# The experts of a graph layer: the second product with its rows stationary and the weights moving, and the queues round it reordered

## The chip, the cores and the metric

One core of one Trainium2 chip runs the whole program. The metric is the time of one execution on the device in microseconds, the median of several runs. PE is TensorE (PEld its weight loads), ACT is ScalarE, DVE is VectorE, POOL is GpSimd, SP is the engine that starts plain transfers.

## What is computed

The program is a graph layer with attention and a GRU, followed by a mixture of eight experts on 6250 rows of 256. Only the experts' part is touched. Each expert takes at most C = 977 rows (`CAP`):

```python
logits = x @ gate_w + gate_b
probs = jax.nn.softmax(logits, axis=-1)
idx = jnp.argmax(probs, axis=-1)
...
hmid = jax.nn.relu(jnp.einsum('ecd,edf->ecf', buf, w1) + b1[:, None, :])
ybuf = jnp.einsum('ecf,efd->ecd', hmid, w2) + b2[:, None, :]
...
y_tok = ybuf[idx, pos_g] * (prb * kept)[:, None]
y = jnp.nan_to_num(y, nan=0.0, posinf=10000.0, neginf=-10000.0)
```

with E = 8 experts, D = 256, F = 1024, all in float32; the result is added to the input rows.

## The kernel before

The stages before the experts (preparing, nodes, edges, GRU, routing) are the same code in both kernels. The stage `experts` loops over e = 0 to 7, with no scheduler: each engine runs the list written in its block, and semaphores hold the engines to each other.

Every product is made of three products of float32r parts (`three`): high by high, high by low and low by high. So each operand is split: ACT copies the high part, DVE or POOL subtracts to get the low part.

**First layer**, 16 steps q (8 blocks f of the hidden size by 2 halves of the rows, 512 and 466 wide), 6 matmuls each, weights `w1` stationary, rows `xT` moving, into banks 2 to 5. So PE can be four steps ahead of `relu`. ACT then runs `relu` (into one of three `hid` buffers) and `hidden_high`; DVE runs `hidden_low`. `relu(q)` waits for `hidden_low(q-3)`. In the first four steps ACT also copies a quarter of `w2_high` each, after which POOL makes `w2_low` in one subtraction of 128x2048.

**Second layer**, four steps g (2 halves of the rows by 2 blocks c of the output), 24 matmuls each: `w2` stationary, `hT` moving, 512 or 466 wide, into banks 6 and 7. The result is transposed: features are on partitions. ACT adds the bias from a column of `bT` (`y_biased`), PE transposes 128x128 blocks back (`y_transposes`, 16 an expert into bank 1), ACT multiplies by the gate (`gated`) into one of four `y` buffers, and DVE runs `finite` on two tiles of 128 rows: three comparisons into masks, three predicated copies, one add. POOL stores two tiles by an indirect transfer each (`store`). Eight tiles (`CT`) make an expert; half of the `y` transposes fall in the first layer of the next expert.

During the second layer of expert e, PE also transposes the rows of expert e + 1 (`x_transposes`, one pair a tile) into bank 0. They come from `normed` (ACT, on rows that `gather` brought), and the result is split by `x_high` (ACT) and `x_low` (DVE, one input from the bank). The transposes of tile t wait for `x_low(t-1)`. ACT copies all of `w1_high` at once between the two layers, and POOL's `first_low` then makes `w1_low`. `w1` and `w2` arrive through one buffer, `incoming`, so the transfer of `w2` waits for `w1_low` and that of the next `w1` for `w2_low`. In the profile `normed` appears as big_p<-big_p, a gather as big_p<-x_d, and both splits as w_high and w_low.

Of the kernel before, what the change touches and what calls it, by code (L numbers as in the profile page):

```python
# [1603 lines left out]
def experts(nc, s, a):  # L1604

    with ExitStack() as ctx:
        def sb(name, shape, dt=F32):
# [7 lines left out]
        G = 2 * DT  # L1615
# [12 lines left out]
        yT = sb("yT", [P, DT, EVEN])  # L1628
        bT = sb("bT", [P, NX * FT + NX * DT])
# [4 lines left out]
        y = sb("y", [P, 4, H])  # L1634
        braw = y[0:NX * FT + NX * DT, 3, 0:P]
# [6 lines left out]
        x_tr, x_ok, h_mm, h_ok, z_mm, z_ok, y_tr, y_st, y_ok = (  # L1642
            sem("x_tr6"), sem("xT_made"), sem("h_mm6"), sem("hidden_made"), sem("yT_mm"), sem("yT_made"),
            sem("y_transposed"), sem("y_stored", 2), sem("y_made"))
# [5 lines left out]
        X_BANK, Y_BANK = 0, 1  # L1650
# [4 lines left out]
        def step(q):  # L1655

            return q % FT, HALVES[q // FT]

# [4 lines left out]
        with nc.Block() as block:  # L1663
            @block.sync
            def _(sp):
                clear_spent(s, sp)
                sp.dma_start(braw[0:NX * FT, :], a.fb1.rearrange("e (k p) -> (e k) p", p=P)).then_inc(b_in, 16)
                sp.dma_start(braw[NX * FT:NX * FT + NX * DT, :], a.fb2.rearrange("e (k p) -> (e k) p", p=P)).then_inc(b_in, 16)
# [8 lines left out]
            def _(pe):  # L1677
                pe.wait_ge(b_in, 32)
                nb = NX * FT + NX * DT
                nc.tensor.transpose(s.bank[Y_BANK][:, 0:nb], braw, s.ident[0:nb, 0:nb]).then_inc(b_tr, 1)  # L1680
# [11 lines left out]

                def y_transposes(e, t):
                    rows = rows_of(t)
                    pe.wait_ge(z_ok, e * G + DT * (t // HT + 1))
                    if e * CT + t > 0:
                        pe.wait_ge(yg_ok, e * CT + t)
                    for c in range(DT):
                        last = nc.tensor.transpose(s.bank[Y_BANK][0:rows, c * P:(c + 1) * P],  # L1699
                                                   yT[:, c, t * P:t * P + rows], s.ident[:, :])  # L1700
                    last.then_inc(y_tr, 1)
# [18 lines left out]
                def second_layer(e, g, f):  # L1720
                    half, c = g // DT, g % DT
                    lo, hi = HALVES[half]
                    part = slice(c * P, (c + 1) * P)
                    return three(s.bank[6 + g % 2][:, 0:hi - lo],
                                 [((w2_high[:, f, part], w2_low[:, f, part]), (hT_high[:, f, lo:hi], hT_low[:, f, lo:hi]))],
                                 f == 0, f == FT - 1)
# [3 lines left out]
                for e in range(NX):  # L1730
                    last = e == NX - 1
                    pe.wait_ge(w1l_ok, e + 1)
                    for q in range(Q):
                        if q % FT == 0:
                            pe.wait_ge(xl_ok, CT if e == 0 else e * CT + HT * (q // FT + 1))
                        first_layer(e, q)
                        if e > 0 and q in (1, 3, 5, 7):
                            y_transposes(e - 1, HT + q // 2)
                    pe.wait_ge(w2l_ok, e + 1)
                    for g in range(G):  # L1740
                        pe.wait_ge(hl_ok, e * Q + FT * (g // DT + 1))
                        if e * G + g >= 2:
                            pe.wait_ge(z_ok, e * G + g - 1)
                        for f in range(FT):
                            end = second_layer(e, g, f)
                            if f == FT - 1:
                                end.then_inc(z_mm, 1)
                            if f in (1, 5) and not last:
                                x_transposes(e + 1, 2 * g + f // 4)
                            if f in (3, 7) and g >= DT:  # L1750
                                y_transposes(e, 2 * (g - DT) + f // 4)
# [311 lines left out]
```

## Time and profile before

| | |
|---|---|
| time of the kernel, median of 3 runs | 3320.78 us (3318.17 to 3329.28) |
| the profiled execution's own time | 3323.17 us |
| its span in the profile | 3321.5 us |
| PE busy, share of the span | 2366.5 us, 71% |
| DVE busy | 1999.1 us, 60% |
| POOL busy | 1942.1 us, 58% |
| ACT busy | 1234.1 us, 37% |
| transfer of one `w1` or `w2` (1024 KB), from issue to landing | 5.3 us |

The experts' part is the last sixth or so of the span. Times below are microseconds from the span's start. A matmul's duration includes its way through the array, so the distance between two starts says what one costs in a stream.

### The profile page before, as it was taken

The numbers are of one execution on the slowest core, as the hardware profiler recorded it, in microseconds if no ns is written. First come the engines' busy times: TensorE is split into PE (matmuls) and PEld (weight loads), VectorE is DVE, ScalarE is ACT, GpSimd is POOL, SyncE is SP. The second block draws the span as 40 slices with busy tenths as digits, with TensorE's granted clock in tenths as the row PEclk, the third lists the DMA queues.
The fourth block names the chain that finished last, engine by engine and source line by source line (L and its number), as shares of the span: only waits on it lengthen the run. The fifth ranks groups of instructions, "written<-read, shape, count | busy, mean of one in ns | idle before, by whom it ended". The sixth has DMA issues, their size and how long they took to land. (4 is left out here: it accounts for less than half of the span.)

```text
span 3321.5 us, 55696 instructions
## 1 busy us (share of the span) xinstructions
PE 2366.5 (71%) x12749; PEld 1791.9 (54%) x12750; DVE 1999.1 (60%) x4594; ACT 1234.1 (37%) x2817; POOL 1942.1 (58%) x1882
## 2 busy tenths in 40 slices
PE   2000087888645453999999999999878885788786
PEld 1000044444334333888888888888744474666565
DVE  8855666666612544666666666666567725455545
ACT  1000022222233332444444444444356632555543
POOL 1388677777777776777777777777600002334432
PEclk7555599999865656999999999999989966999898
DMA  5322156556544553555555555555644463112220
GB/s 196 114 61 61 57 185 191 183 185 189 166 119 136 169 161 113 158 156 156 158 159 156 156 161 158 156 155 162 138 107 141 138 181 64 54 47 66 63 63 18
DMA packets 439950, 436.39 MB, mean 131 GB/s; under 512 B 158736, under 2 KB 379270, under 8 KB 439593
## 3 DMA queue, kind: packets, MB, share of 16 engines
q1 hardware_dynamic: 364415, 245.84, 25.3%
q0 software_dynamic: 75456, 189.71, 20.0%
q14 instruction: 55, 0.45, 0.1%
q8 instruction: 24, 0.39, 0.0%
HBM read 303.71 MB, written 144.02 MB: 135 GB/s over the span
## 5 line engine op out<-in xcount | busy, mean ns | idle before, releaser
L523 POOL DMA_INDIRECT sorted_d<-ea,slot_i x830 | 869.1, 1047 | 277.7 <-issue 237.4
L1055 POOL DMA_INDIRECT qg<-q_tab,eb x880 | 847.4, 963 | 289.1 <-issue 230.2
L1187 DVE TENSOR_TENSOR big_s<-big_s,bank 128x257 f32 x880 | 368.8, 419 | 264.2 <-PE bank L1094 249.4
L1139 ACT ACTIVATE r_full<-hq 128x512 f32<-128x512 f32 x440 | 277.9, 632 | 606.6 <-DVE hq L1180 606.6
L1094 PE MATMUL bank<-r_full,onehots 128*128 128x257 f32 x1760 | 457.2, 382 | 1.5 <-ACT r_full L1139 1.5
L1084 PE MATMUL bank<-big_p,ohT 128*128 x1760 | 347.0, 279 | 0.0
L1081 PE MATMUL bank<-w1c_high,eaT 128*128 128x256 f32 x880 | 321.8, 366 | 0.0
L1094 PEld LDWEIGHTS bank<-r_full,onehots 128*128 128x128 f32 x1760 | 302.5, 192 | 30.9 <-ACT r_full L1139 2.2
L1180 DVE TENSOR_TENSOR hq<-bank,qg 128x512 f32<-128x512 f32 x440 | 301.4, 685 | 13.9 <-DMA qg<-q_tab,eb 8.7
L1071 PE MATMUL bank<-ident_r,onehots 128*128 128x128 f32 x880 | 247.2, 345 | 86.6 <-DVE onehots L1172 84.5
L1918 POOL DMA_INDIRECT big_p<-x_d,slot_from x64 | 66.9, 1045 | 382.9 <-POOLq L1446 363.9
L511 DVE CAST ea<-ea 128x640 fp32r<-128x640 f32 x83 | 42.1, 508 | 406.3 <-DMA ea<-in_edge_attr 387.5
L697 PE MATMUL bank<-fused_w,xnT 128*128 128x512 f32 x400 | 207.7, 667 | 85.0 <-ACT xnT L779 63.3
L687 PE MATMUL bank<-ident,xn 128*128 128x128 f32 x100 | 15.5, 279 | 335.7 <-DVE xn L872 335.7
L1082 PE MATMUL bank<-w1c_low,eaT 128*128 128x256 f32 x880 | 246.4, 280 | 0.0
L1086 PE MATMUL bank<-p,ohT 128*128 x880 | 240.8, 274 | 0.0
L1172 DVE TENSOR_TENSOR onehots<-iota_f,eb 128x256 fp32r<-128x256 f32 x440 | 183.7, 418 | 88.7 <-DMA eb<-sorted_d 83.9
L1926 POOL DMA_INDIRECT out_dram<-y,slot_to x64 | 69.6, 1087 | 274.1 <-DVE y L1888 262.3
L1072 PE MATMUL bank<-ident,eb 128*128 128x128 f32 x880 | 201.2, 280 | 0.0
L1071 PEld LDWEIGHTS bank<-ident_r,onehots 128*128 128x128 f32 x880 | 125.3, 142 | 134.8 <-ACT eaT L1134 62.5
L687 PEld LDWEIGHTS bank<-ident,xn 128*128 128x128 f32 x100 | 12.0, 144 | 337.0 <-issue 337.0
L697 PEld LDWEIGHTS bank<-fused_w,xnT 128*128 128x128 f32 x400 | 80.7, 212 | 180.2 <-issue 110.8
(327 smaller groups left out, 5380.7 us busy)
## 6 DMA issues: line engine op xcount, KB each, us to landing
eb<-sorted_d SPq DMA_DIRECT2D x110, 520.0 KB, 4.5
ea<-in_edge_attr SPq DMA_DIRECT2D x83, 320.0 KB, 3.6
gh_d<-gh SPq DMA_DIRECT2D x50, 384.0 KB
ght<-gh_d SPq DMA_DIRECT2D x50, 384.0 KB, 3.1
incoming<-in_L_ffn_w SPq DMA_DIRECT2D x16, 1024.0 KB, 5.3
qg<-q_tab,eb POOLq DMA_INDIRECT x880
sorted_d<-ea,slot_i POOLq DMA_INDIRECT x830
xt<-x_pad SPq DMA_DIRECT2D x102, 128.0 KB
```

What stands on the lines that cost most here:

```text
L523: g.indirect_dma_start(out=s.sorted_d, out_offset=OFF(ap=slot_i[:, h, j:j + 1], axis=0), in_=ea[:, h, j, :], in_offset=None).then_inc(scat ...
L697: last = nc.tensor.matmul(s.bank[bank][:, 0:right.shape[2]], xnT[:, j, c, :], right[:, c, :], start=c == 0, stop=c == 1)
L1055: g.indirect_dma_start(out=qg[:, q, j, :], out_offset=None, in_=s.q_tab, in_offset=OFF(ap=eb[:, c, n % LOAD, j, AT_DST:AT_ROW].bitcast(I32 ...
L1071: nc.tensor.transpose(bank[:, (2 + j) * P:(3 + j) * P].bitcast(F32R), onehots[:, n, j, :], ident_r[:, :])
L1081: nc.tensor.matmul(into, eaT[:, q, j, :], w1c_high[:, :], start=True, stop=False)
L1082: nc.tensor.matmul(into, eaT[:, q, j, :], w1c_low[:, :], start=False, stop=False)
L1084: nc.tensor.matmul(into, ohT[:, q, j, :], s.big_p[:, ds(block_of[j] * 2 * H + part * H, H)], start=False, stop=False)
L1086: last = nc.tensor.matmul(into, ohT[:, q, j, :], s.p3[:, ds(block_of[j] * H, H)], start=False, stop=True)
L1094: last = nc.tensor.matmul(s.bank[S_BANKS[n % 2][j]][:, 0:SW], onehots[:, n, j, :].bitcast(F32), r_full[:, n % 4, j, :], start=True, stop=True)
L1139: nc.scalar.activation(r_full[:, n % 4, :, 0:H], hq[:, n % 4, :, :], ACT.Relu).then_inc(r_ok, 1)
L1180: v.tensor_tensor(hq[:, n % 4, :, :].rearrange("p j f -> p (j f)"), s.bank[2 + b][:, :], qg[:, q, :, :].rearrange("p j f -> p (j f)"), ALU ...
L1187: v.tensor_tensor(rows, rows, s.bank[S_BANKS[n % 2][j]][:, 0:SW], ALU.add).then_inc(s_ok, 1)
```

## The change

The second layer's product is turned: for each tile t of 128 rows, the `hT` tile is stationary and `w2` (256 wide) moves, so the result has rows on partitions. That is 24 matmuls of 256 columns a tile and 192 an expert, where there were 96 of 512 or 466. `y_transposes`, `y_biased` and `yT` go; `gated` reads the bank of the product. The bias is a 25th matmul of each tile: `ones_rows` (33 rows of ones) by `b2_parts` (high part of b2 in row 0, low part in row 32, zeros between), which is made once at the start. `y` has eight buffers instead of four. Further, the order on the engines changes:

- ACT copies `w1_high` in four pieces, one in each of the first four tiles of the second layer (before: one copy between the layers). `normed` of the next expert's tiles 0 and 1 moves into steps 10 and 12 of the first layer.
- PE transposes x after 12 products of each tile.
- DVE runs `finite(e-1, 2)` and `(e-1, 3)` after steps 1 and 4 (before: 6 and 10), and `finite(e, 0)`, `(e, 1)` after tiles 4 and 6.
- POOL gathers for expert e + 2 and does it after `w2_low` and the stores (before: e + 1, ahead of `w2_low`). For expert 0 it gathers both 1 and 2 after `w2_low`.
- At the start two small transfers of b2 go ahead of the first `w1`, behind a memset on DVE.

```diff
+                def second_layer(e, t):
+                    rows, n = rows_of(t), e * CT + t
+                    tokens = slice(t * P, t * P + rows)
+                    into = y_bank(t)[0:rows, 0:H]
+                    if n >= 2:
+                        pe.wait_ge(yg_ok, n - 1)
+                    nc.tensor.matmul(into, ones_r[:, 0:rows], b2_parts[:, e * H:(e + 1) * H], start=True, stop=False)
+                    for f in range(FT):
+                        end = three(into, [((hT_high[:, f, tokens], hT_low[:, f, tokens]), (w2_high[:, f, :], w2_low[:, f, :]))],
+                                    False, f == FT - 1)
+                        if f == 3 and e < NX - 1:
+                            x_transposes(e + 1, t)
+                    end.then_inc(y_mm, 1)
...
-                        if e > 0 and q in (1, 3, 5, 7):
-                            y_transposes(e - 1, HT + q // 2)
                     pe.wait_ge(w2l_ok, e + 1)
-                    for g in range(G):
...
+                    for t in range(CT):
+                        if t % HT == 0:
+                            pe.wait_ge(hl_ok, e * Q + FT * (t // HT + 1))
+                        second_layer(e, t)
...
-                    act.wait_ge(y_tr, n + 1)
-                    if n >= 4:
-                        act.wait_ge(y_st[t // 2 % 2], 16 * (2 * (n // 4)))
-                    nc.scalar.mul(y[0:rows, t % 4, :], s.bank[Y_BANK][0:rows, 0:H],
+                    act.wait_ge(y_mm, n + 1)
+                    if e > 0:
+                        act.wait_ge(y_st[t // 2], 16 * 2 * e)
+                    nc.scalar.mul(y[0:rows, t, :], y_bank(t)[0:rows, 0:H],
...
+                        if q in (10, 12) and not last:
+                            normed(e + 1, q // 2 - 5)
                     hidden_high(e, Q - 1)
-                    if not last:
-                        act.wait_ge(w1_in, 16 * e + 32)
-                        nc.scalar.copy(w1_high[:, :, :], w1[:, :, :]).then_inc(w1h_ok, 1)
...
+                    for t in range(CT):
+                        if not last:
+                            x_high(e + 1, t)
+                            if t < 4:
+                                w1_piece(e + 1, t)
+                            if t + 2 < CT:
+                                normed(e + 1, t + 2)
+                        gated(e, t)
...
-                        if e > 0 and q in (6, 10):
-                            finite(e - 1, q // 4 + 1)
-                    for g in range(G):
+                        if e > 0 and q in (1, 4):
+                            finite(e - 1, 2 + q // 4)
+                    for t in range(CT):
                         if not last:
-                            x_low(e + 1, 2 * g)
-                            x_low(e + 1, 2 * g + 1)
-                        if g >= DT:
-                            finite(e, g - DT)
+                            x_low(e + 1, t)
+                        if t in (4, 6):
+                            finite(e, t // 2 - 2)
...
-                    if e < NX - 1:
-                        gather(e + 1)
                     g.wait_ge(w2h_ok, FT // 2 * (e + 1))
                     g.tensor_tensor(w2_low[:, :, :], w2[:, :, :], w2_high[:, :, :].bitcast(F32), ALU.subtract).then_inc(w2l_ok, 1)
-                    if e > 0:
+                    if e == 0:
+                        gather(1)
+                    else:
                         store(e - 1, 2)
                         store(e - 1, 3)
+                    if e < NX - 2:
+                        gather(e + 2)
```

On PE, the start of an expert's second layer before (the x transposes, line 1689, come after six products):

```order
L1706 MATMUL bank<-hT_high,w_high 128x512
L1707 MATMUL bank<-hT_low,w_high 128x512
L1708 MATMUL bank<-hT_high,w_low 128x512
L1689 MATMUL bank<-ident,big_p 128x128 x2
L1706 MATMUL bank<-hT_high,w_high 128x512
L1707 MATMUL bank<-hT_low,w_high 128x512
```

And of the changed kernel, the same place, from the last product of the first layer on (the bias is line 1725, the x transposes line 1698):

```order
L1707 MATMUL bank<-xT_high,w_low 128x466
L1725 MATMUL bank<-b_parts,ones_rows 128x256
L1705 MATMUL bank<-w_high,hT_high 128x256
...
L1706 MATMUL bank<-w_low,hT_high 128x256
L1707 MATMUL bank<-w_high,hT_low 128x256
L1698 MATMUL bank<-ident,big_p 128x128 x2
L1705 MATMUL bank<-w_high,hT_high 128x256
```

The transposes moved from behind 6 wide products to behind 13 narrow ones, and no transposes of y stand further down. On DVE, the first layer and what follows it before (`hidden_low` is hT_low, `finite` begins with mask and ends with the add of big_p):

```order
L1888 TENSOR_TENSOR y<-y,big_p 128x512
L1868 TENSOR_TENSOR hT_low<-hid,hT_high 128x512 x7
L1879 TENSOR_TENSOR mask<-y 128x512
...
L1888 TENSOR_TENSOR y<-y,big_p 128x512
L1868 TENSOR_TENSOR hT_low<-hid,hT_high 128x512
L1868 TENSOR_TENSOR hT_low<-hid,hT_high 128x466 x3
L1879 TENSOR_TENSOR mask<-y 128x512
```

And of the changed kernel, from the second `finite` of the first layer to the first of the second layer:

```order
L1871 TENSOR_TENSOR y<-y,big_p 128x512
L1851 TENSOR_TENSOR hT_low<-hid,hT_high 128x512 x3
L1851 TENSOR_TENSOR hT_low<-hid,hT_high 128x466 x8
L1845 TENSOR_TENSOR xT_low<-bank,xT_high 128x2x128 x5
L1862 TENSOR_TENSOR mask<-y 128x512
```

Both instances of `finite` of the first layer now stand ahead of step 5, and nothing stands between step 5 and the end of the layer.

## Rows read from the trace of the kernel before

**Rows 1.** Stages of the experts' part: columns are named in the first row.
```profile
core 0: us, PE busy (x) PEld busy (x) DVE busy (x) ACT busy (x) POOL busy (x), PEclk, DMA share, GB/s
2951.43:2985.97 34.54, 26.39 (x122) 21.49 (x120) 12.71 (x24) 14.51 (x28) 7.78 (x4) 0.90 0.11 31
2985.97:3016.08 30.11, 24.70 (x108) 19.80 (x106) 22.21 (x29) 19.47 (x37) 18.69 (x14) 0.94 0.36 97
2825.99:2857.01 31.02, 25.84 (x121) 21.00 (x120) 9.97 (x19) 14.38 (x28) 5.59 (x2) 0.94 0.11 35
2857.01:3245.05 388.04, 306.47 (x1347) 247.87 (x1346) 209.31 (x312) 203.86 (x390) 158.63 (x108) 0.92 0.20 60
3245.05:3272.91 27.86, 24.40 (x107) 19.87 (x106) 21.42 (x29) 19.58 (x37) 10.29 (x6) 0.94 0.06 21
```

**Rows 2.** Timeline of PE (start us, us, then the operation), first layer's end.
```profile
2947.25 0.76 PE L1706 MATMUL bank<-xT_high,w_high 128*128 128x466 f32 x1 [4.28 <-ACT hid L1781]
2947.80 0.59 PE L1707 MATMUL bank<-xT_low,w_high 128*128 128x466 f32 x1
2948.19 0.59 PE L1708 MATMUL bank<-xT_high,w_low 128*128 128x466 f32 x1
...
2959.73 0.66 PE L1689 MATMUL bank<-ident,big_p 128*128 128x128 f32 x2 [6.74 <-ACT big_p L1767]
```

**Rows 3.** Timeline of PE in the second layer, round one pair of transposes.
```profile
2967.65 0.40 PE L1708 MATMUL bank<-hT_high,w_low 128*128 128x512 f32 x1
2967.89 0.38 PE L1689 MATMUL bank<-ident,big_p 128*128 128x128 f32 x2
2968.34 0.39 PE L1707 MATMUL bank<-hT_low,w_high 128*128 128x512 f32 x1
...
2970.65 0.39 PE L1708 MATMUL bank<-hT_high,w_low 128*128 128x512 f32 x1
```

**Rows 4.** Timeline of PE and PEld, two stretches with short products.
```profile
566.86 1.08 PEld L708 LDWEIGHTS bank<-xnT,wk 128*128 128x128 f32 x8
567.07 1.05 PE L708 MATMUL bank<-xnT,wk 128*128 128x128 f32 x8
...
1502.71 0.28 PE L1082 MATMUL bank<-w1c_low,eaT 128*128 128x256 f32 x1
1502.83 0.39 PE L1084 MATMUL bank<-big_p,ohT 128*128 x2
```

**Rows 5.** Timeline of DVE and POOL, round the two `w_low` subtractions.
```profile
2941.18 5.27 DVE L1868 TENSOR_TENSOR hT_low<-hid,hT_high 128x512 fp32r<-128x512 f32 x1
2941.35 4.54 POOL L1937 TENSOR_TENSOR w_low<-incoming,w_high 128x2048 fp32r<-128x2048 f32 x1
...
2959.17 4.55 POOL L1912 TENSOR_TENSOR w_low<-incoming,w_high 128x2048 fp32r<-128x2048 f32 x1 [1.83 <-ACT w_high L1833]
2960.86 0.42 DVE L1862 TENSOR_TENSOR xT_low<-bank,xT_high 128x256 fp32r<-128x256 f32 x1 [2.82 <-ACT xT_high L1773]
```

**Rows 6.** Timeline of ACT in the first layer, q = 3 of an expert.
```profile
2992.63 0.70 ACT L1781 ACTIVATE hid<-bank,bT 128x512 f32<-128x512 f32 x1
2993.21 0.62 ACT L1787 CAST hT_high<-hid 128x512 fp32r<-128x512 f32 x1
2993.72 0.63 ACT L1829 CAST w_high<-incoming 128x512 fp32r<-128x512 f32 x1
```

**Rows 7.** Timeline of DVE: first and last instruction of one `finite`.
```profile
2949.28 0.69 DVE L1879 TENSOR_TENSOR mask<-y 128x512 bf16<-128x512 f32 x1
...
2953.33 0.69 DVE L1888 TENSOR_TENSOR y<-y,big_p 128x512 f32<-128x512 f32 x1
```

**Rows 8.** Timeline at the start of the experts' part: a gather, who waits.
```profile
2791.29 0.94 POOL L1918 DMA_INDIRECT big_p<-x_d,slot_from  x1 [0.30 <-issue]
...
2797.42 0.60 ACT L1767 ACTIVATE big_p<-big_p 128x256 f32<-128x256 f32 x1 [3.78 <-DMA big_p<-x_d,slot_from]
```

**Rows 9.** Timeline at the end of the program: last add of the last `finite`.
```profile
3311.45 0.69 DVE L1888 TENSOR_TENSOR y<-y,big_p 128x512 f32<-128x512 f32 x1
```

More of the change, by code:

```diff
@@ L1657, in step, with y_bank @@
             return q % FT, HALVES[q // FT]
+        def y_bank(t):
+            return s.bank[6 + t % 2]
         def x_bank(e, t):
@@ L1677, in _ @@
             def _(pe):
-                pe.wait_ge(b_in, 32)
-                nb = NX * FT + NX * DT
-                nc.tensor.transpose(s.bank[Y_BANK][:, 0:nb], braw, s.ident[0:nb, 0:nb]).then_inc(b_tr, 1)
+                pe.wait_ge(b_in, 16)
+                nb = NX * FT
+                nc.tensor.transpose(s.bank[7][:, 0:nb], braw, s.ident[0:nb, 0:nb]).then_inc(b_tr, 1)
                 pe.wait_ge(b_ok, 1)
@@ L1691, in x_transposes @@
                     last.then_inc(x_tr, 1)
[L1693 to L1701, printed above, removed]
                 def three(into, terms, first, last):
@@ L1730, in _ @@
                 for e in range(NX):
-                    last = e == NX - 1
                     pe.wait_ge(w1l_ok, e + 1)
@@ L1736, in _ @@
                         first_layer(e, q)
-                        if e > 0 and q in (1, 3, 5, 7):
-                            y_transposes(e - 1, HT + q // 2)
                     pe.wait_ge(w2l_ok, e + 1)
-                    for g in range(G):
[L1741 to L1751, printed above, removed]
-                for t in range(HT, CT):
-                    y_transposes(NX - 1, t)
+                    if e == 0:
+                        pe.wait_ge(b2_ok, 3)
+                    for t in range(CT):
+                        if t % HT == 0:
+                            pe.wait_ge(hl_ok, e * Q + FT * (t // HT + 1))
+                        second_layer(e, t)
             @block.scalar
             def _(act):
+                act.wait_ge(b2_zero, 2)
                 act.wait_ge(b_tr, 1)
-                nc.scalar.copy(bT[:, :], s.bank[Y_BANK][:, 0:NX * FT + NX * DT]).then_inc(b_ok, 1)
+                nc.scalar.copy(bT[:, :], s.bank[7][:, 0:NX * FT]).then_inc(b_ok, 1)
                 act.wait_ge(b_ok, 1)
@@ L1821, in _ @@
                             hidden_high(e, q - 1)
-                        if e > 0 and q in (2, 4, 6, 8):
-                            gated(e - 1, HT + q // 2 - 1)
                         if q < FT // 2:
@@ L1947, in _ @@
                     store(NX - 1, k)
-                for j in range(2):
-                    g.wait_ge(y_st[j], 16 * NX * CT // 2)
+                for j in range(CT // 2):
+                    g.wait_ge(y_st[j], 16 * 2 * NX)
 def build(nc, a):
```

89 lines of the change are left out of this document (38 added, 51 removed).

## The prediction, on record before the changed kernel ran

> **What bounds the kernel now.** I first read the stages by their window table, then PE's timeline in one expert, then the other engines' timelines at the places where PE stands still. The experts' part starts near 2782 and takes the last 540 us. From expert 1 on it repeats: the first layers of experts 1 and 7 start at 2857.01 and 3245.05, so six periods take 388.04 us, 64.7 each, and one of them is 30.1 of first layer and 34.5 of second [rows 1]. PE is busy in 24.7 and 26.4 of these, and no other engine is busier than 22.2 in either, so PE sets the pace, with waits. There are two. Near the end of the first layer PE waits 4.28 us for `relu` [rows 2], because ACT stood on `hidden_low`: DVE's 128x512 subtraction took 5.27 us while POOL made `w2_low` [rows 5]. At the start of the second layer PE waits 6.74 us for `normed` [rows 2], which stands in ACT's list behind the rest of the first layer and the whole copy of `w1_high`. After each wait PE runs at the lower clock for a while: 466 columns then come every 0.39 us [rows 2]. In a full stream 512 columns come every 0.231 us (2968.34 to 2970.65 is ten of them), and a pair of transposes adds about 0.23 to its place (2967.65 to 2968.34 is 0.69 for two products and the pair) [rows 3].
>
> **The product itself.** Before, an expert's second layer is 48 matmuls at 0.231 and 48 at 0.210 (scaled by columns): 21.2 us. After, it is 8 x 25 = 200 matmuls of 256 columns, each with its own 128-column load of 4-byte weights. The nearest rows are two: one 256-column float32r product to the next start is 0.12 us, but between bfloat16 neighbours; and eight loads in a row, with products that stream as long, start (1.08 - 0.19)/7 = 0.127 us apart at most, their matmuls (1.05 - 0.275)/7 = 0.111 (0.19 and 0.275 being the last one's own length) [rows 4]. I take 0.122, between the two and near the float32r row: 24.4 us, with 22.2 and 25.4 as bounds. The bias matmuls are 8 of the 200, 1 us. So the turned product costs 3.2 us more an expert. What pays is the 8 pairs of `y_transposes`: 8 x 0.23 = 1.8. Alone, this half of the change would lose 1.4 us an expert, some 11 in all.
>
> **The second layer's waits.** Now ACT has done `normed` of two tiles before the layer starts, and PE has 13 products to do ahead of the first transposes, so the 6.74 us and the low clock after them go. What is late next? I walk through it from S, the start of the layer; a tile is 25 x 0.122 + 0.23 = 3.3. ACT ends its first-layer list at S + 3.7 (worked out below), so `x_low(0)` ends at about S + 4.8, just when the transposes of tile 1 come (S + 3.3 + 1.6). After that ACT needs 1.7 us of each 3.3. Its fourth `w1_high` piece ends near S + 12.6, POOL makes `w1_low` to S + 17.1. DVE's `x_low(4)` reads the bank and passes (0.42 us beside the other `w_low`), but `finite(e, 0)` at S + 15.8 waits till 17.1 as `hidden_low` did [rows 5], and takes 4.7 us [rows 7]: to S + 21.8. `x_low(5)` follows at 22.2, and the transposes of tile 6 wanted it at S + 21.4: a new wait of about 1. The layer is 24.4 + 8 x 0.23 + 1 = 27.3, against 34.5. `w1_low` ends ten us before it is needed, and `w2`'s transfer, behind it, still lands some 4 us before the layer ends (5.3 us from issue, in the table above). Bounds: 25 (short cadence, no wait) and 30.
>
> **The first layer.** It changes only in order, and I find no gain. From its start T, PE makes a step in 1.39 (second half 1.27); ACT needs 0.58 + 0.51 for a step and 0.51 for a piece of `w2_high` [rows 6]. The pieces are done near T + 7.9, and POOL then starts `w2_low`, since the gathers no longer stand ahead of it. DVE has begun `finite(e-1, 2)` at T + 6.4 after two `hidden_low`. If all its instructions block like `hidden_low`, it ends at 6.4 + 4.7 + 4.5 = T + 15.6 instead of 11.1. `relu(5)` needs `hidden_low(2)`, so it runs at T + 16.3; PE has finished step 8 at 12.4 and waits 4.6 for a bank. The low clock after it costs 1.4. `finite(e-1, 3)` then holds DVE from 18.1 to 22.8, `relu(8)` comes at 23.4 and PE waits 1.9 more before step 12; four steps of 1.27 from 24.1 end at T + 29.2. Before it was 30.1. ACT, with two `normed` added, is done at T + 33, which is the S + 3.7 used above. Behind POOL's later gathers nothing waits: they run from T + 25 to 36, `first_low` is due at T + 42. If the predicated copies are not blocked the layer is 26.5; if a second stretch at the low clock is added it is 31.
>
> A rule of the Trainium skill bears on this ("SBUF — State Buffer", section "Who interferes with whom"): a VectorE instruction with two SBUF inputs is blocked for the whole of a GpSimd instruction that reads SBUF, and one with a single SBUF input outside the two-port modes is not. The 5.27 against 0.42 above agrees. By it the predicated copies, with mask and value in SBUF, block too, which gives the 29.2; without it the sum would use 26.5.
>
> **The ends.** At the start, the b2 transfers put `w1` back by 1 to 2 us, but PE waits for the second half of the gathered rows, which reached ACT at 2797.42, 5.2 us after POOL's last gather ended [rows 8]; so 0. In expert 0 the gather for expert 1 now starts behind `w2_low`, at about 2802 + 12.4 = 2814; its first half lands 4 x 1.24 + 5.2 later, at 2824, and ACT has `normed(1, 0)` in its list near 2820. That stalls `relu` and costs PE about 3. So the second layer of expert 0 starts at 2829 instead of 2825.99, and the first layer of expert 1 at 2829 + 27.3 = 2856.3. Six periods of 29.2 + 27.3 = 56.5 end at 3195.3. The first layer of expert 7 takes 28.5 without `normed` (27.9 before). Its second layer starts at 3223.8, eight tiles without x transposes take 24.4, `gated` 0.6, the last `finite` 4.7, and from its end to the end of the span it was 3321.5 - 3312.1 = 9.4 [rows 9]: 3262.9. Before, that tail took 48.6 from 3272.91, since four tiles of y were left to transpose, gate and clean one after another, with waits for four y buffers.
>
> **The sum.** Expert 0 +3 and -3.7; six periods of -8.2, that is -49; expert 7 +0.6 and -9.5. That is -58.6 against the span of 3321.5, or 3323.2 - 58.6 = 3264.6 for the profiled execution. The median of the runs shown stands 2.4 below that execution: about 3262.
>
> **Rivals.** (1) *The forecast*, 3262, own range 3250 to 3276: 0.50. (2) *DVE is freer*: the early `finite` is past before POOL starts, or its copies run beside POOL, so the first layer is 26.5 in seven experts: -2.7 x 7, 3243. For it, `finite` begins 1.5 us ahead of `w2_low`; against it, the chain of its instructions leaves gaps in which POOL gets in. 0.20. (3) *DVE is worse*: moving both `finite` ahead of step 5 starves `relu` twice in each layer instead of once, the clock falls twice, and ACT arrives late at the second layer, so that its early tiles wait too. 3 us an expert: 3283. 0.15. (4) *The gain is given back*: ACT or DVE carries a lateness from period to period, and a period ends at 63 or more: 3310 to 3330, 0.07. Against it, ACT's and DVE's busy time in a period, 34 and 35 us [rows 1], is far under 56. (5) *Slower: the loads show.* If a load of 4-byte weights can't run under a 256-column product, 200 matmuls cost 0.19 each (a load's own duration), 38 us instead of 24.4: +13.6 in eight experts, 3371. It decides from 0.122 + 58.6/1600 = 0.159 a matmul on. Against it, the eight loads in 1.08 us [rows 4]. 0.08.
>
> The Trainium skill speaks for it ("TensorE: Matmul & The Clock Gate", Part 3, "The mechanism"): a weight load overlaps running matmuls only when its row group differs, and full tiles have one group. By that rule 192 loads would lie open, and the kernel would be slower.
>
> **How the numbers follow.** About 0.3% is what a measurement of this kernel can tell from no change: 3310.8 to 3330.7. Forecast, (2), (3) and half of (4) are faster: 0.89. Half of (4) is the same, 0.03; (5) is slower, 0.08. The bounds of cadence (22.2 to 25.4 in eight experts, -18 to +8) and of the first layer (26.5 to 31 in seven, -19 to +13), not added fully, give 3236 to 3290, which takes in (2) and (3) and leaves out (4) and (5) and a little of the others, 0.2.
>
> **What would show it.** Starts of L1705 products in the second layer 0.12 apart; a second layer of 27 us with at most one wait of about 1 for `x_low`; a first layer of 29 with a wait of over 4 us for `relu` near step 9 and a shorter one near step 12; the first `finite` of the layer some 9 us long under `w2_low`; 39 us from the last second layer's start to the end. The prediction is wrong if the products stand 0.16 apart or more, or if the first layer comes out clearly under 27 or over 32.

## The result, and the profile of the changed kernel

The changed kernel takes 3277.2 us (median of 4 runs, 3275.8 to 3277.45), against 3321.95 for the kernel before in the same session (4 runs, 3318.17 to 3329.28): a ratio of 0.9862, 95% interval 0.9844 to 0.9879, or 45 us less. The profiled execution took 3275.8 us, its span is 3274.1. Forecast were 3262, and a span 58.6 us shorter; it is 47.4 us shorter.

The window table of the changed kernel, with the same stages as [rows 1] (columns: window, us, then busy time of each engine with its instructions, granted clock of PE, DMA share, GB/s): expert 0's first and second layer, the six periods, one first and one second layer among them, and the first layer of expert 7.

```profile
2800.20:2825.85 25.65, 24.18 (x96) 19.46 (x96) 14.20 (x14) 16.38 (x31) 12.88 (x9) 0.91 0.28 77
2825.85:2854.46 28.61, 28.49 (x217) 26.29 (x217) 14.69 (x25) 15.17 (x33) 14.44 (x11) 1.00 0.37 92
2854.46:3202.65 348.19, 317.62 (x1874) 276.28 (x1873) 212.60 (x313) 191.61 (x384) 150.58 (x100) 0.94 0.21 64
2970.58:2999.99 29.41, 24.41 (x98) 19.72 (x96) 21.05 (x29) 17.06 (x32) 14.06 (x10) 0.88 0.19 66
2999.99:3028.58 28.59, 28.48 (x217) 26.29 (x217) 14.36 (x25) 14.87 (x33) 12.40 (x9) 1.00 0.27 79
3202.65:3232.09 29.44, 24.47 (x99) 19.75 (x97) 21.48 (x29) 17.10 (x32) 11.76 (x7) 0.88 0.04 11
```

A period is 348.19 / 6 = 58.03 us, against 64.67 in [rows 1]. The second layer fell from 34.5 to 28.6: PE is busy in all of it, at the full clock (1.00 where it was 0.90). The first layer hardly changed, 29.4 against 30.1. The span's 47.4 us, stage by stage: 1.5 come from ahead of the first product (it starts at 2800.20, before at 2801.72), where the prediction had 0; expert 0 gives +1.4 in its first layer and -2.4 in its second; the six periods -39.9; expert 7's first layer +1.6; the tail from 3232.09 on takes 42.0 instead of 48.6, -6.6. Against the forecast of each stage, the 11.2 us that the span is over it are some +9.1 in seven second layers (28.6 for 27.3), +2.9 in the tail (42.0 for 39.1), +2.3 in seven first layers, -1.6 in expert 0's first layer and -1.5 ahead of it. The other 4 us between 3262 and 3277 are the step from a profiled execution to the median: the forecast put the median 2.4 below, and here it is 1.4 above.

PE's timeline in the first layer shows the two waits that are left, both for `relu`, in this and in each of the other six first layers.

```profile
2987.34 0.76 PE L1705 MATMUL bank<-xT_high,w_high 128*128 128x466 f32 x1 [4.07 <-ACT hid L1776]
2994.73 0.48 PE L1705 MATMUL bank<-xT_high,w_high 128*128 128x466 f32 x1 [0.92 <-ACT hid L1776]
```

They answer to the 4.28 of [rows 2]; the 6.74 for `normed` is gone. What makes the longer one is on DVE and POOL: `finite(e-1, 2)` begins at 2977.04, POOL's `w2_low` at 2978.61, and the second predicated copy takes 4.87 us where the others take 0.75.

```profile
2977.04 0.68 DVE L1862 TENSOR_TENSOR mask<-y 128x512 bf16<-128x512 f32 x1
...
2978.54 0.75 DVE L1866 COPY_PREDICATED y<-mask,zerob 128x512 f32<-128x512 uint16 x1
2979.44 4.87 DVE L1868 COPY_PREDICATED y<-mask,fix 128x512 f32<-128x512 uint16 x1
...
2985.21 0.69 DVE L1871 TENSOR_TENSOR y<-y,big_p 128x512 f32<-128x512 f32 x1
```

```profile
2978.61 5.11 POOL L1922 TENSOR_TENSOR w_low<-incoming,w_high 128x2048 fp32r<-128x2048 f32 x1 [4.12 <-ACT w_high L1817]
```

This `finite` is 8.9 us long instead of 4.7 [rows 7], and the copy ends at 2984.3, 0.6 us after POOL. `hidden_low` stands behind it, and `relu` behind that, as ACT's timeline shows:

```profile
2986.60 0.69 ACT L1776 ACTIVATE hid<-bank,bT 128x512 f32<-128x512 f32 x1 [6.97 <-DVE hT_low L1851]
```

So far all is near the forecast. Where the second layers lose time against it shows in the timeline of PE and PEld (weight loads) at the border of two tiles of y.

```profile
3013.80 0.19 PEld L1706 LDWEIGHTS bank<-w_low,hT_high 128*128 128x128 f32 x1
3013.92 0.28 PE L1706 MATMUL bank<-w_low,hT_high 128*128 128x256 f32 x1
3013.92 0.19 PEld L1707 LDWEIGHTS bank<-w_high,hT_low 128*128 128x128 f32 x1
3014.03 0.28 PE L1707 MATMUL bank<-w_high,hT_low 128*128 128x256 f32 x1
3014.24 0.18 PEld L1725 LDWEIGHTS bank<-b_parts,ones_rows 33*128 33x128 f32 x1
3014.25 0.38 PE L1725 MATMUL bank<-b_parts,ones_rows 33*128 33x256 f32 x1
3014.56 0.19 PEld L1705 LDWEIGHTS bank<-w_high,hT_high 128*128 128x128 f32 x1
3014.56 0.38 PE L1705 MATMUL bank<-w_high,hT_high 128*128 128x256 f32 x1
3014.67 0.19 PEld L1706 LDWEIGHTS bank<-w_low,hT_high 128*128 128x128 f32 x1
3014.78 0.28 PE L1706 MATMUL bank<-w_low,hT_high 128*128 128x256 f32 x1
```

Among full tiles each load starts one product early: that of the 3014.03 product at 3013.92. Products then start 0.117 apart, and the loads cost nothing. The load of the 33-row bias tile starts only at 3014.24, with its own product, and so does the next load, the first of 128 rows again. From 3014.03 to 3014.78 are 0.75 us for three products, where 0.35 would do: the bias costs 0.52 us a tile and not the 0.12 of my sum. That is 3.2 us a layer, and the layer is only 1.3 over its forecast, since two other terms came out lower: the full tiles' cadence, 0.117 for 0.122 (192 of them, -1.0), and the wait of 1 us that did not come. Part of the hit on the layer is luck.

### The profile page after: what moved, and what is told of

Its sections match the earlier page's. It is cut to its first block and busy times, and to the rows that moved or that the text cites. A ratio compares the mean times of both kernels' runs of the same rounds, so it can differ in the third digit from the quotient of the medians.

```text
span 3274.1 us, 56994 instructions
## 1 busy us (share of the span) xinstructions
PE 2374.0 (73%) x13453; PEld 1824.6 (56%) x13454; DVE 2009.4 (61%) x4599; ACT 1215.9 (37%) x2809; POOL 1941.2 (59%) x1882
## 3 DMA queue, kind: packets, MB, share of 16 engines
q1 hardware_dynamic: 364387, 245.85, 25.7%
## 5 line engine op out<-in xcount | busy, mean ns | idle before, releaser
L697 PE MATMUL bank<-fused_w,xnT 128*128 128x512 f32 x400 | 204.3, 658 | 87.4 <-ACT xnT L779 59.8
L1081 PEld LDWEIGHTS bank<-w1c_high,eaT 128*128 128x128 f32 x880 | 169.6, 193 | 5.2
```

The lines of the kernel that those rows point to most:

```text
L697: last = nc.tensor.matmul(s.bank[bank][:, 0:right.shape[2]], xnT[:, j, c, :], right[:, c, :], start=c == 0, stop=c == 1)
L1081: nc.tensor.matmul(into, eaT[:, q, j, :], w1c_high[:, :], start=True, stop=False)
```

## The experiments

Each kernel was timed beside runs of the kernel before. "Period" is a sixth of the time from the first layer of expert 1 to that of expert 7 in its own profile; the times are medians. Layers are those of experts 1 to 6; where these differ much, the range is given.

| kernel | time, us | ratio to before (95%) | period, us | first / second layer |
|---|---|---|---|---|
| before | 3321 | 1 | 64.7 | 30.1 / 34.5 |
| the change | 3277.2 | 0.986 (0.984 to 0.988) | 58.0 | 29.4 / 28.6 |
| bias on 128 rows | 3265.3 | 0.984 (0.982 to 0.985) | 56.5 | 29.3 / 27.2 |
| no bias product | 3259.1 | 0.981 (0.980 to 0.983) | 56.2 | 29.3 / 26.8 |
| bias product twice | 3278.2 (one run) | | 59.0 | 29.4 (once 31.0) / 29.3 |
| w2_low in pieces | 3273.1 | 0.986 (0.984 to 0.988) | 57.8 | 28.6 to 30.2 / 28.6 |
| the turned product alone | 3320.6 | 1.000 (0.999 to 1.001) | 65.4 | 28.9 to 29.5 / 35.5 to 37.0 |
| the order alone | 3293.0 | 0.992 (0.991 to 0.994) | 59.8 | 29.2 to 32.4 / 28.8 to 29.7 |
| finite late | 3275.2 | 0.986 (0.985 to 0.988) | 57.9 | 26.6 / 31.4 (once 30.7) |
| bias on 128 rows, finite by tile, one bank | 3288.0 | 0.990 (0.988 to 0.992) | 59.8 | 24.7 to 26.3 / 29.1 to 37.0 |
| bias on 128 rows, two banks, finite late | 3248.5 | 0.979 (0.978 to 0.981) | 54.4 | 26.6 / 28.0 |
| bias on 128 rows, two banks, finite by tile | 3227.9 | 0.972 (0.971 to 0.974) | 51.2 | 25.7 / 25.5 |
| the same, both w_low in pieces | 3226.7 | 0.972 (0.970 to 0.973) | 51.8 | 23.6 to 28.0 / 25.2 to 26.8 |

**The bias rows.** Three kernels around the one product. First, the same numbers, padded with zero rows to a full tile:

```diff
-        BR = 33
+        BR = P
```

> The bias product gets 128 stationary rows instead of 33 (zeros in the others); nothing else changes. In the changed kernel a bias matmul costs 0.49 us of its tile where its neighbours cost 0.12. Theory A: what costs is the switch to a stationary tile of fewer rows and back. Then the bias costs 0.12 as any other, each of the 64 tiles is 0.37 shorter (3.21 with x transposes, 2.98 without), and the kernel is 64 x 0.37 = 24 us faster than 3277: about 3253. Theory B: what costs is the start of a new group in the other bank, or the wait for gated. Then the tiles stay at 3.57 and 3.35 and the time at 3277.

```profile
3010.78 0.19 PEld L1707 LDWEIGHTS bank<-w_high,hT_low 128*128 128x128 f32 x1
3010.90 0.28 PE L1707 MATMUL bank<-w_high,hT_low 128*128 128x256 f32 x1
3010.90 0.19 PEld L1725 LDWEIGHTS bank<-b_parts,ones_rows 128*128 128x128 f32 x1
3011.02 0.28 PE L1725 MATMUL bank<-b_parts,ones_rows 128*128 128x256 f32 x1
3011.14 0.28 PE L1705 MATMUL bank<-w_high,hT_high 128*128 128x256 f32 x1
```

In this timeline of PE and PEld the bias load starts a product early like the rest, and the product costs 0.12. It still opens a new group in the other bank and still stands behind the wait for `gated`, so theory B is out. A tile falls from 3.57 to 3.15 us, 0.42 x 64 = 27 us in all, yet the kernel gains only 12 where 24 were expected: with shorter tiles PE comes too early to the transposes of tile 6 and waits for `x_low(5)`, which stands behind a `finite`.

```profile
3020.42 0.44 PE L1698 MATMUL bank<-ident,big_p 128*128 128x128 f32 x2 [1.39 <-DVE xT_low L1845]
```

That is the "new wait of about 1" of the prediction, at its place; the changed kernel's longer tiles had hidden it. The second layer is 27.2 (forecast 27.3), the period 56.5 (forecast 56.5) and the tail from 3224.17 is 39.1 (forecast 39.1).

Then without the product (b2 is left out of the output):

```diff
-                    nc.tensor.matmul(into, ones_r[:, 0:rows], b2_parts[:, e * H:(e + 1) * H], start=True, stop=False)
```

> Leaves out the bias product of the second layer (the output lacks b2); the first product of a tile starts the group. Theory A (shape switch): a tile is 24 x 0.12 + 0.22 = 3.1 with x transposes and 2.86 without, 0.49 less in each of 64: 3277 - 31 = 3246, and 7 or 8 below the run with full rows. Theory B (start of a group in the other bank): about 0.12 less a tile, 3269.

3246 was expected and 3259 came, for the same reason. Against the bias on 128 rows it is 6 us less by the medians, but only 3.3 by the two profiles from expert 1's start to the end, where 64 x 0.12 is 7.7: a second layer falls by 0.4 and not by 1, as PE's waits for `x_low` grow to 1.6 and 0.4. Third, with the product issued twice (the output has b2 twice):

```diff
                     nc.tensor.matmul(into, ones_r[:, 0:rows], b2_parts[:, e * H:(e + 1) * H], start=True, stop=False)
+                    nc.tensor.matmul(into, ones_r[:, 0:rows], b2_parts[:, e * H:(e + 1) * H], start=False, stop=False)
```

> Adds the 33-row bias product twice in a row (the output has b2 twice). If the cost is paid at each switch between 33 and 128 rows, the second product adds 0.12 a tile, 8 us in all: 3285. If every product with 33 rows is slow by itself, it adds 0.49 a tile, 31 us: 3308. If it is the start of a group (theory B), also 0.12 and 3285.

```profile
3013.12 0.28 PE L1707 MATMUL bank<-w_high,hT_low 128*128 128x256 f32 x1
3013.33 0.38 PE L1725 MATMUL bank<-b_parts,ones_rows 33*128 33x256 f32 x1
3013.44 0.19 PEld L1726 LDWEIGHTS bank<-b_parts,ones_rows 33*128 33x128 f32 x1
3013.55 0.28 PE L1726 MATMUL bank<-b_parts,ones_rows 33*128 33x256 f32 x1
3013.76 0.38 PE L1705 MATMUL bank<-w_high,hT_high 128*128 128x256 f32 x1
3013.99 0.28 PE L1706 MATMUL bank<-w_low,hT_high 128*128 128x256 f32 x1
```

Four products from 3013.12 to 3013.99 take 0.87, against 0.75 for three: the second 33-row product adds 0.12, and its load is early again. The period grows by 0.9, which is 8 x 0.12; from the experts' first product on, this execution takes 6.7 us more than the changed kernel's. That its time is only 1 us above 3277 comes from what stands ahead: that product starts at 2795.57 here and at 2800.20 there. So the cost is that of the change between 33 and 128 rows, there and back, and not of a 33-row product.

**Which half of the change gains.** The turned product with the old order on ACT, DVE and POOL (the whole of `w1_high` and two `normed` between the layers, `finite` at 6 and 10, the gather for the next expert ahead of `w2_low`; the lines of the gather and of `w1_piece` in the old place are left out here):

```diff
-                        if q in (10, 12) and not last:
-                            normed(e + 1, q // 2 - 5)
                     hidden_high(e, Q - 1)
+                    if not last:
+                        for k in range(4):
+                            w1_piece(e + 1, k)
+                        for t in range(2):
+                            normed(e + 1, t)
...
-                        if e > 0 and q in (1, 4):
-                            finite(e - 1, 2 + q // 4)
+                        if e > 0 and q in (6, 10):
+                            finite(e - 1, q // 4 + 1)
```

> Only the turned product of the change, with the eight y buffers and the bias rows; the order of ACT, DVE and POOL is that of the kernel before (the whole of w1_high and two normed stand between the layers, finite at steps 6 and 10, the gather for the next expert ahead of w2_low). Theory A, the prediction's, with the bias step as now measured: the product alone gains nothing in a period. First layer about 30; second layer 28.6 of products and transposes, and the first x transposes, which PE reaches 1.6 us after the layer's start instead of 0.5, still wait some 5 us for normed, with 1.4 behind it at the lower clock: 35. A period of 65 against 64.7 before, and only the tail, 42 instead of 48.6, is gained: 3312 to 3320. Theory B, the turned product is the gain by itself, since it takes the y transposes and the biased copies out of PE's and ACT's lists: under 3300.

Nothing is gained, as theory A has it. The tail is 41.7 instead of 48.6, and six periods of 65.4 against 64.7 and expert 0 give it back, with the wait for `normed` at its old place in PE's timeline:

```profile
2961.36 0.66 PE L1698 MATMUL bank<-ident,big_p 128*128 128x128 f32 x2 [5.69 <-ACT big_p L1762]
```

The order of ACT alone, on the kernel before (DVE's `finite` and POOL's gathers stay where they were):

```diff
                     hidden_high(e, Q - 1)
-                    if not last:
-                        act.wait_ge(w1_in, 16 * e + 32)
-                        nc.scalar.copy(w1_high[:, :, :], w1[:, :, :]).then_inc(w1h_ok, 1)
-                    if not last:
-                        for t in range(2):
-                            normed(e + 1, t)
...
+                                if g < 2:
+                                    w1_piece(e + 1, 2 * g + k)
```

(The two `normed` stand at q = 10 and 12, as in the change.)

> The product of the kernel before (weights stationary, y transposes, four y buffers), with two things of the change alone: the two normed ahead of the layer at steps 10 and 12 of the first layer, and the copy of w1_high in four pieces within the second. Theory A, the order is the gain: the wait of 6.74 us for normed and the 1.4 us at the lower clock after it go in seven layers, and about 1 comes back in later waits of the second layer, where ACT now has the pieces beside its biased and gated copies: 7 x 7 = 49 us under the kernel before, 3272. Theory B, ACT then holds PE up in the second layer, since it has three copies more there than in the changed kernel: half of it is given back, 3295. Theory C, the order is worth nothing without the turned product: over 3312.

28 us of the 45: less than theory A's 49 and near theory B's time, though with another cause than B's three copies. In PE's timeline the 6.74 us are gone and a wait for `x_low` is there; ACT's timeline shows why.

```profile
2954.30 0.44 PE L1689 MATMUL bank<-ident,big_p 128*128 128x128 f32 x2 [3.06 <-DVE xT_low L1865]
```

```profile
2950.41 0.65 ACT L1781 ACTIVATE hid<-bank,bT 128x466 f32<-128x466 f32 x1 [3.45 <-DVE hT_low L1871]
...
2953.43 0.36 ACT L1773 CAST xT_high<-bank 128x256 fp32r<-128x256 f32 x1
```

The `finite` at step 10 holds the last `hidden_low`, ACT waits 3.45 us for them, and `x_high(0)` comes 6.7 us after the layer's start at 2946.69. The two runs do not add up to the change. Alone the product loses 0.8 us a period; from the run with ACT's order to the changed kernel a period falls by 1.8 (59.8 to 58.0). But three things lie between these two: the product, the place of `finite`, and POOL's gathers, which went behind `w2_low`. The place alone is worth nothing (next run). The other two no run separates, so how the 1.8 divide stays open.

**finite's place.** In the changed kernel, back to steps 6 and 10:

```diff
-                        if e > 0 and q in (1, 4):
-                            finite(e - 1, 2 + q // 4)
+                        if e > 0 and q in (6, 10):
+                            finite(e - 1, q // 4 + 1)
```

> The changed kernel with the two finite of the last y pairs at steps 6 and 10, as before, instead of 1 and 4. Theory A, any finite of a whole pair (4.7 us) next to POOL's 4.6 us holds relu up, wherever it stands: PE's wait moves to a later step and the first layer stays at 29 to 30: 3272 to 3285. Theory B, the early place is what costs, because finite is caught by w2_low there: late, DVE has only hidden_low caught, the first layer is 26.5 and the time 3257.

The first layer is that of theory B, 26.6, and the time that of theory A. The 2.8 us come back in the second layer, where PE's timeline has two waits that the changed kernel hasn't:

```profile
3008.99 0.44 PE L1698 MATMUL bank<-ident,big_p 128*128 128x128 f32 x2 [1.82 <-DVE xT_low L1845]
3027.86 0.44 PE L1698 MATMUL bank<-ident,big_p 128*128 128x128 f32 x2 [0.81 <-DVE xT_low L1845]
```

Early `finite` makes PE wait within the first layer, late `finite` makes ACT late for the second; the place alone is worth nothing.

This run also shows a part of the change that the prediction gave no gain, POOL's order. `finite` stands at steps 6 and 10 here as in the turned product alone, and yet the first layer is 26.6 and not 29.4. There `w2_low` waits behind the eight gathers, starts 14.8 us into the layer and catches a `finite`; here it starts at 8.0 and catches a `hidden_low`. POOL's and DVE's timelines, first of the turned product alone (layer from 2924.14), then of this run (layer from 2974.96):

```profile
2938.94 4.62 POOL L1925 TENSOR_TENSOR w_low<-incoming,w_high 128x2048 fp32r<-128x2048 f32 x1
2938.36 5.50 DVE L1865 TENSOR_SCALAR mask<-y 128x512 bf16<-128x512 f32 x1
```

```profile
2983.00 4.61 POOL L1922 TENSOR_TENSOR w_low<-incoming,w_high 128x2048 fp32r<-128x2048 f32 x1 [4.11 <-ACT w_high L1817]
2984.04 4.72 DVE L1851 TENSOR_TENSOR hT_low<-hid,hT_high 128x512 fp32r<-128x512 f32 x2 [0.92 <-ACT hT_high L1782]
```

PE's wait for `relu` is 5.4 us in the first and 3.0 in the second. ACT's new order does not do this: with it alone `w2_low` still starts 20.0 us into the layer, and the layer stays near 30. No run moves POOL's gathers alone.

Then POOL's `w2_low` in four pieces, each behind its copy of ACT:

```diff
-                    g.wait_ge(w2h_ok, FT // 2 * (e + 1))
-                    g.tensor_tensor(w2_low[:, :, :], w2[:, :, :], w2_high[:, :, :].bitcast(F32), ALU.subtract).then_inc(w2l_ok, 1)
+                    for k in range(FT // 2):
+                        two = slice(2 * k, 2 * k + 2)
+                        g.wait_ge(w2h_ok, FT // 2 * e + k + 1)
+                        g.tensor_tensor(w2_low[:, two, :], w2[:, two, :], w2_high[:, two, :].bitcast(F32), ALU.subtract).then_inc(w2l_ok, 1)
```

> POOL makes w2_low in four subtractions of 128x512, each as soon as ACT has copied its quarter, instead of one of 128x2048 after the last. Theory of the blocked DVE: only about half of it (two pieces of 1.15) falls into the finite that now takes 9.5 us, the others fall where DVE waits for ACT anyway, so relu(5) comes some 2.5 us earlier, the first layer falls from 29.4 to about 27, and the kernel by 2.5 x 7 = 17 to about 3260. Rival: DVE's whole list is what is late (finite twice and the subtractions, whatever POOL does), the wait just moves to step 12: under 5 us faster, 3272 or more. Second rival: four pieces each hold DVE at its start, and the total is no smaller: 3277.

It gains 4 us over the changed kernel, which is the first rival's time. POOL still stands at a store when the first copies are done and then makes three pieces in one stretch, and DVE's `hidden_low` stands beside them instead of `finite`:

```profile
2975.52 4.26 POOL L1924 TENSOR_TENSOR w_low<-incoming,w_high 128x512 fp32r<-128x512 f32 x3
```

```profile
2975.81 4.52 DVE L1851 TENSOR_TENSOR hT_low<-hid,hT_high 128x512 fp32r<-128x512 f32 x2 [3.11 <-ACT hT_high L1782]
...
2980.26 0.68 DVE L1862 TENSOR_TENSOR mask<-y 128x512 bf16<-128x512 f32 x1
```

**Towards a better kernel.** On the kernel with the bias on 128 rows, `finite` works on one tile at a time, in more places:

```diff
-                        if e > 0 and q in (1, 4):
-                            finite(e - 1, 2 + q // 4)
+                        if e > 0 and q in (2, 10, 13):
+                            finite(e - 1, {2: 5, 10: 6, 13: 7}[q])
...
+                        if last and t > 0:
+                            finite(e, t - 1)
+                        elif not last and t in (2, 3, 5, 6, 7):
+                            finite(e, {2: 0, 3: 1, 5: 2, 6: 3, 7: 4}[t])
```

> The changed kernel with the bias product on 128 rows and finite on one tile at a time, about 2.5 us instead of 4.7: for tiles 5, 6 and 7 behind steps 2, 10 and 13 of the next first layer, the others within the second layer (tiles 0 to 4 behind the x_low of tiles 2, 3, 5, 6 and 7), and in the last expert each one tile behind its gated. Theory A: relu has three hid buffers and PE four banks, about three steps of 1.4 us in hand, so a stop of DVE costs PE only what is over about 4 us. w2_low's 4.6 us and a finite of 2.5 fit in apart, and did not together (8.9 us in one stretch): the first layer is 22 to 24 instead of 29.4, the second 26 to 27.2, the tail 2 us less. From 3265 with the bias on 128 rows: 7 x 6 + 2 less, 3221. Theory B, the waits of the first layer come from ACT's and DVE's load, not from the length of one stop, and only move: 3245 to 3265. Theory C, the second layer is now short of DVE: x_low comes late behind a finite in five tiles, and half of the gain is given back there: 3240.

Slower than the kernel it was built on, 3288 against 3265. The first layer is short, but the second grows to 29 to 37 us, with waits for `x_low` of up to 4.2 us: theory C, and worse than it said. In DVE's timeline an add of `finite` is caught under `w1_low`, and `x_low` stands behind it.

```profile
2963.98 5.01 DVE L1871 TENSOR_TENSOR y<-y,big_p 128x256 f32<-128x256 f32 x1
2968.92 0.41 DVE L1845 TENSOR_TENSOR xT_low<-bank,xT_high 128x256 fp32r<-128x256 f32 x1
```

So room was given to `x_low` first: on the kernel with the bias on 128 rows and `finite` at 6 and 10, bank 1, free since the y transposes went, takes every other x tile.

```diff
-            return s.bank[t if e == 0 else X_BANK]
+            return s.bank[t if e == 0 else t % 2]
...
-                        pe.wait_ge(xl_ok, e * CT + t)
+                        pe.wait_ge(xl_ok, e * CT + t - 1)
```

> The changed kernel with the bias product on 128 rows, finite at steps 6 and 10, and the x transposes of experts 1 to 7 in two PSUM banks in turn (bank 1 is free since the y transposes are gone), so that those of tile t wait for x_low of tile t-2 and no longer of t-1. Finite at 6 and 10 alone made the first layer 26.65 instead of 29.4 and gave it back in the second, 31.4 instead of 28.6, with waits of 1.8 and 0.8 us for x_low. Theory A, these waits and the lower clock behind them come from the one bank: the first layer stays 26.65, the second is eight tiles of 3.15, 25.4. From 3265 with the bias on 128 rows: 7 x 2.7 + 7 x 1.8 less, 3234. Theory B, ACT is late with x_high after a short first layer, so a second bank only moves the wait by a tile: 3255.

3248.5, between the theories: the waits for `x_low` fall to one of 0.74, and another of 1.52 appears for ACT's `gated`, before the bias product of an early tile. With `finite` by tile at q = 8 and 12 of the first layer and behind `x_low` of tiles 2 to 7 in the second, and on POOL `w1_low` ahead of the gather, and the gather for expert 1 ahead of the first `w2_low`:

```diff
-                        if e > 0 and q in (1, 4):
-                            finite(e - 1, 2 + q // 4)
+                        if e > 0 and q in (8, 12):
+                            finite(e - 1, q // 4 + 4)
...
-                        if t in (4, 6):
-                            finite(e, t // 2 - 2)
+                        if t > 1:
+                            finite(e, t - 2)
```

> The same two banks and 128-row bias, with finite on one tile at a time: tiles 6 and 7 behind steps 8 and 12 of the next first layer, tiles 0 to 5 behind x_low of tiles 2 to 7; on POOL w1_low stands ahead of the gather for the expert after next, and the gather for expert 1 ahead of the first w2_low. In the first trial of finite by tile PE waited 2.6 to 4.2 us for x_low three times in a second layer, where w1_low held a finite (5.0 us instead of 0.4) and the one bank left no room. Theory A, with a tile's more room these waits fall under 1 us and the clock stays up: second layer 25.5; the first has 16 hidden_low of 0.65, two finite of 2.6 and the 4.6 of w2_low on DVE, 20.2 in all, and is bound by PE and that at 23 to 25. From 3265: 7 x (5.3 + 1.7) + 3.7 less, 3212. Theory B, DVE, with some 47 us of work and stops in a period of 50, is the bound by now and the waits come back: 3235 or more.

3227.9, between theory A's 3212 and theory B's 3235: 49 us less than the changed kernel, 37 less than that with the bias on 128 rows. The windows of one first and one second layer:

```profile
2954.84:2980.54 25.70, 23.18 (x99) 19.22 (x97) 19.95 (x38) 17.09 (x32) 12.72 (x9) 0.93 0.32 88
2980.54:3005.97 25.43, 25.43 (x217) 25.42 (x216) 21.01 (x44) 14.75 (x33) 13.10 (x10) 1.00 0.25 76
```

The second layer has no wait at all, as theory A had it; the first keeps one, 2.52 us for `relu`, behind a `hidden_low` that stood beside `w2_low`; A had 23 to 25 us for this layer. Last, both `w_low` in pieces on top of it:

```diff
+                    for k in range(4):
+                        c, part = k // 2, slice(k % 2 * FF // 2, (k % 2 + 1) * FF // 2)
+                        g.wait_ge(w1h_ok, 4 * e + k + 1)
+                        g.tensor_tensor(w1_low[:, c, part], w1[:, c, part], w1_high[:, c, part].bitcast(F32),
+                                        ALU.subtract).then_inc(w1l_ok, 1)
```

> The kernel with two banks, the 128-row bias and finite by tile, and besides both w1_low and w2_low on POOL in four pieces of some 1.15 us, each behind its own copy of ACT. With w2_low whole, DVE's hidden_low stood 4.7 us beside it in each first layer, and PE waited 2.5 us for relu with the lower clock behind it: 25.7 instead of some 22.5. Theory A, the length of one stop counts: pieces of 1.15 us with gaps fit into the three hid buffers, and the 4.7 us stop of a finite under w1_low goes as well. The first layer is 22.5 to 23.5: 3228 - 7 x 2.6, 3210. Theory B, the sum of the stops counts, since DVE is full: 3225 to 3228.

3226.7, theory B: in POOL's timeline three of the four pieces again run in one stretch, 3.80 us from 2958.33, and some first layers are 23.6 and others 28.0. Cutting the stop up did not take it away here, where POOL came late to it.

## Why the prediction was right, and where it missed

The sign held, and most of the mechanism: the order of ACT's list takes the 6.74 us away, the product alone gains nothing, and the tail shrinks. The time stands 15 us above the forecast, within its range.

- **The bias product is the term that was mis-sized.** "8 of the 200, 1 us" should have been 8 x 0.52 = 4.2 us an expert. I priced its load by full-tile rows, which say nothing of a tile of another height between them. Padded to 128 rows it costs what was forecast, and the period and the tail then come out at 56.5 and 39.1. Span against span, from the start of expert 1's first layer to the end, that kernel takes 3263.3 - 2855.58 = 407.7 us and the changed one 3274.1 - 2854.46 = 419.6; the sum's own figure, 3262.9 - 2856.3, is 406.6.
- **The product alone** was to lose 1.4 us an expert, 11 in all, and that with a cheap bias. It loses 0.8 a period and nothing in all (3320.6 against 3320.6). Besides the tail, the sum had priced the y transposes by their place in the stream alone, and left out what PE waits round the transposes: in the kernel before 1.41 us for `x_low` at the last x tile and 0.36, 0.41 and 0.37 for ACT at those of y, in each of the six periods. None of these four is left in the run with the turned product alone.
- **Cadence of the full tiles**: 0.122 forecast, 0.116 to 0.119 measured (ten products from 3009.30 to 3010.46, and the rows above). The rival in which loads show did not happen. By the Trainium skill ("TensorE: Matmul & The Clock Gate", Part 3, "The mechanism") a load overlaps running products only when its row group differs. The trace disagrees for full tiles: their loads all start a product early, and products stand 0.117 us apart where a load takes 0.19. The same section names a second case, a load into the background weight buffer, which the prediction had left out; the early loads fit that, though no trace shows to which buffer they go. The loads that lie open are those between tiles of unequal height, 33 and 128 rows.
- **Waits of the second layer**: about 1 us for `x_low` at tile 6 was forecast. The changed kernel shows none over 0.5 us, as its tiles are 3.57 and not 3.3 us long; with 3.15 it is 1.39.
- **First layer**: 29.2 forecast, 29.4 measured, with waits of 4.07 and 0.92 for 4.6 and 1.9. The predicated copy does stand beside `w2_low`, 4.87 us against 0.75. By the Trainium skill ("SBUF — State Buffer", "Who interferes with whom") a VectorE instruction with two SBUF inputs contends with a GpSimd one that reads SBUF. The trace agrees: 4.87 us for a copy with mask and value in SBUF. The forecast "no gain" of this layer hides a gain and a loss, though: by the runs above POOL's earlier `w2_low` takes some 3 us off it (26.6 with `finite` late), and the early `finite` puts them back.
- **Expert 0**: +3 forecast, +1.4 measured. ACT waited 2.11 us for the gathered rows, PE 1.33; I had let the whole stall through.
- **What I did not see**: the parts are not additive. My sum has ACT's order at 8.6 us a period (7.2 less in the second layer, and the 1.4 that the product was to cost); alone it gives 4.9, as the `finite` at step 10 makes ACT late for the new place. That the change also moves `finite` ahead I had booked as a loss only. The place is neutral in a period, 58.0 and 57.9, because what it costs in one layer it saves in the other.

## What to carry to other kernels

When a small product is put among full ones, look at the height of its stationary tile, not at its columns: pad it to full height with zeros, or keep all of its kind together. When a wait is removed, test each part of the change alone before crediting any (here POOL's was not), and follow the late engine over the border of the next stage. A buffer that the change frees (here a PSUM bank) can be worth a further change: together with finer `finite` and another order on POOL it gave another 37 us, and finer `finite` without it lost 23.

## What the runs showed of the hardware

- 128x128 loads of 4-byte weights are hidden entirely under 256-column float32r products, 0.117 us apart at the full clock, though a load takes 0.19.
- A load after a change between 33 and 128 rows starts only with its own product: 0.75 us for three products instead of 0.35, so 0.4 us there and back. A second 33-row product in between costs 0.12. Other heights were not tried.
- Predicated copies (4.87 us instead of 0.75), comparisons with one input (4.70 us instead of 0.28 in the kernel with two banks and `finite` by tile), adds (5.01 instead of 0.42) and subtractions (5.27 instead of 0.69) on DVE were each seen standing beside a subtraction of POOL, whose own time was 4.54 to 5.11 us; a subtraction with one input in PSUM was not, 0.42 [rows 5].
